# Giving experts' rows out in pages of 128, one tile at a time, in a two-block mixture-of-experts kernel

## The diff under test

`slot_in` has 47 x 128 rows, in pages of 128. A group is now one tile of both sequences (eight groups in place of four): whenever an expert's count passes into a new page, it gets the next free page (`new_pages`), so tile i is always at rows 128 i. TensorE makes the counts after each group. The choice of tile t is in step t + 5, its placing in step t + 6, its scatter behind that. The whole of `slot_in` is zeroed once, by one transfer, and the loads of the retention's weights follow the first modulation, both on the SyncE queue. The rows and columns of the second modulation are made in step 10, finished by VectorE in step 12 and repeated by TensorE behind the last placing. The expert steps use Silu on ScalarE in place of Tanh and one VectorE product. In the two last MLPs the low part of the hidden features goes from VectorE to GpSimd. The diff, cut to its core:

```diff
-PITCH = CAP + P
-SPARE_TILES = NT - 2 * B * T // P
-ROWS = E * PITCH + SPARE_TILES * P
+ROWS = NT * P
...
-    END = J + 7
+    GROUPS = tuple((t, 1) for t in range(J))
+    G = len(GROUPS)
+    LAST = [t + n - 1 for t, n in GROUPS]
+    CHOOSE, PLACE = 5, 6
+    END = J + 5
...
+            sp.wait_ge(rows_done, 2)
+            sp.wait_ge(cols_done, 1)
+            for name in ("w_qkvg", "w_o"):
+                full = lay0[name + "_raw"]
+                for k in range(full.shape[1]):
+                    sp.dma_start(full[:, k].rearrange("p (j n) -> p j n", j=J), a[name][:, :, k].rearrange("j p n -> p j n")).then_inc(raw_in, 16)
             sp.wait_ge(ready, 3)
-            for i in range(SPARE_TILES):
-                sp.dma_start(slot_in[E * PITCH + i * P:E * PITCH + (i + 1) * P, :], m["zeros"][:]).then_inc(padded, 16)
-            sp.wait_ge(loaded, 16 * n_loaded)
-            sp.wait_ge(pad_rows, 1)
-            for e in range(0, E, 2):
-                first = nc.sync.value_load(m["pad_row"][0:1, e:e + 1], min_val=0, max_val=ROWS - P)
-                sp.dma_start(slot_in[bass.ds(first, P), :], m["zeros"][:]).then_inc(padded, 16)
-            sp.wait_ge(padded, 16 * (SPARE_TILES + E))
+            sp.dma_start(slot_in.rearrange("(i p) d -> p i d", p=P), m["zeros"][:].unsqueeze(1).to_broadcast([P, NT, D])).then_inc(zeroed, 16)
             sp.wait_ge(scattered, 16 * 2 * B * J)
-            sp.wait_ge(tabled, 1)
             for i in range(NT):
                 if i >= AHEAD:
                     sp.wait_ge(e_xT.sem, e_xT.now(i - AHEAD))
-                first = nc.sync.value_load(lay0["table"][1:2, i:i + 1], min_val=0, max_val=ROWS - P)
-                sp.dma_start(m["xin"][i % AHEAD][:], slot_in[bass.ds(first, P), :]).then_inc(x_in[i % AHEAD], 16)
+                sp.dma_start(m["xin"][i % AHEAD][:], slot_in[i * P:(i + 1) * P, :]).then_inc(x_in[i % AHEAD], 16)
...
-                pool.wait_ge(slots_out.sem, slots_out.now(t // 2))
+                pool.wait_ge(slots_out.sem, slots_out.now(group(t)))
+                if t == 0:
+                    pool.wait_ge(zeroed, 16)
...
-                if 0 <= k - 8 < J:
-                    scatter(k - 8)
+                if 0 <= k - 7 < J:
+                    scatter(k - 7)
+            for t in range(END - 6, J):
+                scatter(t)
...
-            pool.wait_ge(rows_done, 4)
-            pool.wait_ge(cols_done, 2)
-            for name in ("w_qkvg", "w_o"):
-                full = lay0[name + "_raw"]
-                for k in range(full.shape[1]):
-                    pool.dma_start(full[:, k].rearrange("p (j n) -> p j n", j=J), a[name][:, :, k].rearrange("j p n -> p j n")).then_inc(raw_in, 16)
             at = 8
             for i in range(at):
                 store(i)
+            pool.wait_ge(rows_done, 4)
+            pool.wait_ge(cols_done, 2)
             pool.wait_ge(raw_in, 16 * (KC + HV // P))
...
+            def new_pages(g):
+                s = g % 2
+                limit, offset = m["limit"], m["offset"]
+                v.wait_ge(counts.sem, counts.now(g))
+                step(nc.vector.tensor_tensor(m["above"][:], CNT.unsqueeze(2).to_broadcast([P, E, E]), m["steps128"][:], ALU.is_gt))
+                step(nc.vector.tensor_reduce(m["pages"][:], m["above"][:], AX.X, ALU.add))
+                step(nc.vector.tensor_scalar(limit[1 - s][:], m["pages"][:], float(P), None, ALU.mult))
+                nc.vector.tensor_tensor(m["reach"][:], limit[1 - s][:], offset[s][:], ALU.add)
+                step(nc.vector.tensor_tensor(m["grown"][:], limit[1 - s][:], limit[s][:], ALU.subtract))
+                step(nc.vector.tensor_tensor_scan(m["ends"][:, g, :], m["ones"][:, 0:E], m["grown"][:],
+                                                  m["ends"][:, g - 1, E - 1:E] if g else 0.0, ALU.mult, ALU.add))
+                step(nc.vector.tensor_tensor(m["ahead"][:], m["ends"][:, g, :], m["reach"][:], ALU.subtract))
+                step(nc.vector.scalar_tensor_tensor(m["further"][:], m["grown"][:], 0.0, m["ahead"][:], ALU.is_gt, ALU.mult))
+                step(nc.vector.tensor_tensor(offset[1 - s][:], offset[s][:], m["further"][:], ALU.add))
+
             def place(g):
-                s = g % 2
-                value = lay0["slot_value"][:, :, g * GT:(g + 1) * GT]
+                s, n = g % 2, wide(g)
+                where, later = m["position"][s][:, 0:n], m["later"][s][:, 0:n]
+                value = lay0["slot_value"][:, :, GROUPS[g][0] * B:GROUPS[g][0] * B + n]
+                new_pages(g)
                 v.wait_ge(position.sem, position.now(g))
-                step(nc.vector.tensor_tensor(m["position"][s][:], PS(g), over_tiles(m["capacity"][:]), ALU.add))
+                nc.vector.tensor_tensor(where, PS(g), over_tiles(m["offset"][s][:], n), ALU.add)
+                step(nc.vector.tensor_tensor(later, PS(g), over_tiles(m["limit"][s][:], n), ALU.is_ge))
                 v.sem_inc(position_in.sem, 1)
+                step(nc.vector.tensor_tensor(later, later, over_tiles(m["further"][:], n), ALU.mult))
+                step(nc.vector.tensor_tensor(where, where, later, ALU.add))
                 for k, name in enumerate(("first", "second")):
-                    last = nc.vector.tensor_tensor(m["pick_" + name][s][:], chosen(k, g), m["position"][s][:], ALU.mult)
+                    last = nc.vector.tensor_tensor(m["pick_" + name][s][:, 0:n], chosen(k, g), where, ALU.mult)
                 step(last)
                 for k, name in enumerate(("first", "second")):
-                    last = nc.vector.tensor_reduce(value[:, k], m["pick_" + name][s][:], AX.X, ALU.add)
+                    last = nc.vector.tensor_reduce(value[:, k], m["pick_" + name][s][:, 0:n], AX.X, ALU.add)
                 step(last)
-                nc.vector.tensor_copy(keep["slot"][:, :, 2 * g:2 * g + 2, :].rearrange("p k t b -> p k (t b)"), value
-                                      ).then_inc(slots_out.sem, 1)
+                nc.vector.tensor_copy(keep["slot"][:, :, tokens(g), :].rearrange("p k t b -> p k (t b)"), value).then_inc(slots_out.sem, 1)
...
             def make_table():
-                v.wait_ge(counts, 1)
-                nc.vector.tensor_tensor(m["pad_row"][:], CNT, m["capacity"][:], ALU.add).then_inc(pad_rows, 1)
-                step(nc.vector.tensor_tensor(m["above"][:], CNT.unsqueeze(2).to_broadcast([P, E, E]), m["steps128"][:], ALU.is_gt))
...
+                step(nc.vector.tensor_scalar(flat(m["passed"][:]), flat(m["ends"][:]), m["row"][:], None, ALU.is_le))
+                step(nc.vector.tensor_tensor(m["passed"][:], m["passed"][:], over_tiles(m["worth"][:], G), ALU.mult))
+                nc.vector.tensor_reduce(m["numbers"][:, 0:1], flat(m["passed"][:]), AX.X, ALU.add).then_inc(numbers, 1)
                 v.wait_ge(numbers_turned, 1)
...
-                if k >= 7 and k % 2 and (k - 7) // 2 < G:
-                    place((k - 7) // 2)
-                if k == 10:
+                if k - PLACE in LAST:
+                    place(LAST.index(k - PLACE))
+                if k - CHOOSE in LAST:
+                    choose(LAST.index(k - CHOOSE))
+                if k == END - 1:
                     finish_rows(1)
-                if k == 11:
                     columns(1)
             make_table()
...
-                v.wait_ge(e_th.sem, e_th.now(i))
-                step(nc.vector.scalar_tensor_tensor(m["e_silu"][i % 2][:], m["e_th"][i % 2][:], 1.0, GU(i)[:, 0:FE], ALU.add, ALU.mult))
+                v.wait_ge(e_silu.sem, e_silu.now(i))
                 nc.vector.tensor_tensor(m["e_hid"][i % 2][:], m["e_silu"][i % 2][:], GU(i)[:, FE:2 * FE], ALU.mult).then_inc(e_hid.sem, 1)
...
-            picks = lay0["chosen"][:].rearrange("p k n e -> p (k n) e")
-            v.wait_ge(scattered, 16 * 2 * B * J)
-            step(nc.vector.tensor_tensor(picks, picks, lay0["move"][:].unsqueeze(1).to_broadcast([P, 2 * J * B, E]), ALU.mult))
-            step(nc.vector.tensor_reduce(m["moved"][:], picks, AX.X, ALU.add))
-            nc.vector.tensor_tensor(keep["slot"][:].rearrange("p k t b -> p (k t b)"), lay0["slot_value"][:].rearrange("p k n -> p (k n)"),
-                                    m["moved"][:], ALU.add)
...
-            act.wait_ge(ready, 3)
-            act.wait_ge(pad_rows, 1)
-            for e in range(1, E, 2):
-                first = nc.scalar.value_load(m["pad_row"][0:1, e:e + 1], min_val=0, max_val=ROWS - P)
-                act.dma_start(slot_in[bass.ds(first, P), :], m["zeros"][:]).then_inc(padded, 16)
...
-            def expert_tanh(i):
+            def expert_silu(i):
                 act.wait_ge(e_gu.sem, e_gu.now(i))
-                nc.scalar.activation(m["e_th"][i % 2][:], GU(i)[:, 0:FE], ACT.Tanh, scale=0.5).then_inc(e_th.sem, 1)
+                if i >= 2:
+                    act.wait_ge(e_hid.sem, e_hid.now(i - 2))
+                nc.scalar.activation(m["e_silu"][i % 2][:], GU(i)[:, 0:FE], ACT.Silu).then_inc(e_silu.sem, 1)
```

(181 more changed lines are left out.)

40 lines of the change are left out of this document (19 added, 21 removed).

## What the kernel has to compute

```python
x = L0_attn_x                                            # (2, 1024, 256)
mod = (silu(L0_c) @ L0_wmod).reshape(2, 6, 1, -1)         # first modulation
h = layernorm(x) * (1 + ca) + sa
x = x + ga * time_mix(h)                                  # shift, k/v, scan over time, output
h = layernorm(x) * (1 + cb) + sb
probs = softmax(h @ router_w)                             # 16 experts
w, idx = top_k(probs, 2); w = w / w.sum()
x = x + gb * sum_k w_k * (silu(h @ gate_w[idx_k]) * (h @ up_w[idx_k])) @ down_w[idx_k]
mod = (silu(L1_c) @ L1_wmod).reshape(2, 6, 1, -1)         # second modulation
...                                                       # retention with gated MLP, then a dequantised gated MLP
```

## Where the time went without the edit

| | us |
|---|---|
| median of three runs | 683.29 |
| the profiled execution's own time | 683.62 |
| its span | 681.8 |
| TensorE matmul busy in it | 571.0 (84%) |
| VectorE busy in it | 407.2 (60%) |
| scatter to `slot_in` on GpSimd, mean of one of 32 | 0.982, and 8.8 of issue idle in all |
| load of a tile from `slot_in`, issue to landing | 2.1 |
| from 120 to 140: granted TensorE clock | 0.50 |
| from 140 to 160: TensorE matmul busy, DMA share | 1.03, 0.96 |
| from 490 to 570: TensorE matmul busy | 80.0 |

### Profiler output for the unedited kernel

One profiled execution on the slowest core, in us unless ns is written; L12 is line 12 of the kernel. 1 busy time (PEld: TensorE's weight loads), 2 busy tenths in 40 slices (PEclk: granted clock), 3 DMA queues, 4 the chain that ended last, 5 costly groups with the idle time before them and its releaser, 6 DMA issues. The chain is left out here.

```text
span 681.8 us, 10334 instructions
## 1 busy us (share of the span) xinstructions
PE 571.0 (84%) x3374; PEld 479.9 (70%) x3374; DVE 407.2 (60%) x1131; ACT 254.5 (37%) x585; POOL 260.8 (38%) x353
## 2 busy tenths in 40 slices
PE   2878996706989923899999999975999998999996
PEld 2467764605768812688888888864888887888886
DVE  4745786322324416877887788752466776775754
ACT  1453331002535511444454545421545324333332
POOL 2211247470693337859888956420000000000000
PEclk9988886557979965899999999986999999999998
DMA  8971002185435423311221122002011020000000
GB/s 260 225 205 60 0 33 86 69 276 142 147 108 178 140 76 97 106 43 35 79 77 36 36 53 50 6 1 39 13 19 24 13 32 1 1 31 1 32 32 31
DMA packets 69492, 49.31 MB, mean 72 GB/s; under 512 B 48769, under 2 KB 63489, under 8 KB 69313
## 3 DMA queue, kind: packets, MB, share of 16 engines
q1 hardware_dynamic: 60768, 30.18, 17.2%
q0 software_dynamic: 5904, 16.65, 7.5%
q10 hardware_dynamic: 2768, 1.83, 1.0%
HBM read 32.12 MB, written 16.52 MB: 71 GB/s over the span
## 5 line engine op out<-in xcount | busy, mean ns | idle before, releaser
L1427 ACT CAST mlp_h_hi<-mlp_hid 128x512 fp32r<-128x512 f32 (+1 forms) x48 | 29.8, 620 | 47.1 <-DVE mlp_hid L1325 25.0
L730 DVE SCALAR_TENSOR_TENSOR front_e_silu<-front_e_th,bank 128x96 f32<-128x96 f32 x47 | 12.0, 255 | 57.7 <-ACT front_e_th L855 57.7
L1058 PE MATMUL bank<-w_exp,front_e_f 128*128 x188 | 44.3, 360 | 0.4
L1333 DVE TENSOR_TENSOR mlp_h_lo<-mlp_hid,mlp_h_hi 128x512 fp32r<-128x512 f32 (+1 forms) x48 | 33.0, 688 | 18.5 <-ACT mlp_h_hi L1427 18.5
L460 POOL DMA_DIRECT2D slot_out<-front_yout x47 | 25.8, 550 | 47.1 <-ACT front_yout L861 45.2
L1568 POOL DMA_INDIRECT ret_y<-slot_out,slot x32 | 34.5, 1078 | 16.2 <-POOLq L191 8.2
L110 PE MATMUL bank<-w_qkvg_hi,ret_f_hi 128*128 128x512 f32 x96 | 38.9, 405 | 0.6 <-DVE ret_f_lo L1691 0.6
L1268 POOL TENSOR_TENSOR mlp_ve<-mlp_mv,ln_eps 128x4 f32<-128x4 f32 x4 | 1.0, 260 | 98.0 <-DVE mlp_mv L254 98.0
L110 PE MATMUL bank<-mlp_f_hi,w_mlp_hi 128*128 128x512 f32 x88 | 36.1, 410 | 2.8 <-DVE mlp_f_lo L1301 2.8
L110 PE MATMUL bank<-w_qkvg_lo,ret_f_hi 128*128 128x512 f32 x96 | 38.1, 397 | 0.0
L110 PE MATMUL bank<-w_qkvg_hi,ret_f_lo 128*128 128x512 f32 x96 | 37.9, 395 | 0.0
(11 more groups left out here) (283 smaller groups left out, 1757.0 us busy)
## 6 DMA issues: line engine op xcount, KB each, us to landing
front_xin<-slot_in SPq DMA_DIRECT2D x47, 128.0 KB, 2.1
slot_out<-front_yout POOLq DMA_DIRECT2D x47, 128.0 KB, 2.2
ret_rope<-in_rope SPq DMA_DIRECT2D x8, 512.0 KB, 3.6
slot_in<-front_zeros SPq DMA_DIRECT2D x23, 128.0 KB, 4.2
x<-in_x SPq DMA_DIRECT2D x8, 256.0 KB, 8.4
out<-x SPq DMA_DIRECT2D x8, 256.0 KB, 2.3
w_exp<-in_w_gate SPq DMA_DIRECT2D x8, 192.0 KB, 4.2
w_exp<-in_w_up SPq DMA_DIRECT2D x8, 192.0 KB, 4.2
```

Of the source, the lines that this page charges most:

```text
L730: step(nc.vector.scalar_tensor_tensor(m["e_silu"][i % 2][:], m["e_th"][i % 2][:], 1.0, GU(i)[:, 0:FE], ALU.add, ALU.mult))
L1058: last = nc.tensor.matmul(GU(i)[:, 0:2 * FE], m["e_f"][i % 2][:, c, :], lay0["w_exp"][:, bass.ds(expert, 1), c * 2 * FE:(c + 1) * 2 * FE]. ...
L1333: nc.vector.tensor_tensor(m["h"][1][part, j, :], m["hid"][g % 2][part, :], f32(m["h"][0][part, j, :]), ALU.subtract).then_inc(h_lo.sem, 1)
L1427: nc.scalar.copy(m["h"][0][hidden(j), j, :], m["hid"][g % 2][hidden(j), :]).then_inc(h_hi.sem, 1)
```

## Measured

New time over old: 1.011, so slower.

The changed kernel takes 690.5 us (median of four runs, 689.29 to 691.51) against 683.42 us for the kernel before beside it: ratio 1.011, 95% interval 1.0087 to 1.0134, slower by 7.1 us. The profiled execution took 691.51 us, with a span of 689.7 us against 681.8.

What follows compares the result with a forecast made beforehand. VectorE was taken to limit the pipeline steps and TensorE the expert loop and last MLPs. 17.5 - 13.2 - 1 = 3.3 us slower, plus 1.5 us for TensorE's clock, gave 688 us, range 674 to 698.

Steps and rivals of the forecast that it cites:

- 17.5 + 1.5: Ahead of the last row numbers: 17.5 us later from added VectorE work, 1.5 us more for TensorE's lower clock.
- what lies behind them: From the last row numbers on: 13.2 us saved up to the first turned tile, 1 us in expert loop and MLPs.
- some 6 us of work in such a step: Pipeline before the expert tiles: VectorE busy about 6 us of an undisturbed 7.7 us step in the kernel before.
- 6.5 us of VectorE work for a tile: Changed pipeline, VectorE for each tile: choice 2.4 us, placing 1.9 us, pages 2.2 us, together 6.5 us.
- 12.5 us for a full step: Changed pipeline: a full step lasts about 12.5 us instead of 7.7 to 9.5, with VectorE as its limit.
- the way from the last row numbers to the first expert tile: Between pipeline and expert loop: 22.8 us shrinks to 9.6 us (four scatters, landing, load, turning), saving 13.2 us.
- The mis-sized term: Pipeline: TensorE, idle half of each step, may get the lower clock and make VectorE wait for counts; 1.5 us added.
- the clock's term: TensorE in the pipeline steps: a lower granted clock delays the counts VectorE needs, 1.5 us slower.
- 8 x (6.5 - 2.2): VectorE choice, placing and pages: 6.5 us a tile after the change, some 2.2 us a tile before it.
- The other mis-sized term: Expert loop and last MLPs, bound by TensorE: less VectorE work there buys little, 1 us of gain.
- The way to the other side: Pipeline: better overlap gives 10.5 us steps, row numbers at about 140 us, kernel 673 us; faster was given 0.32.

## Looking back

### Why the prediction was right, and where its terms were off

The forecast was 688 us, slower by 4.8 us in its sum; the change takes 690.5 us, slower by 7.1 us. The way there was right, more VectorE work ahead of the expert tiles that costs more than the shorter way behind it saves. That the total came so close is in part luck: in the profile the last row numbers came 7.7 us later than forecast (26.7 us of delay against 17.5 + 1.5), and what lies behind them gave 4.6 us more than forecast (18.8 against 14.2).

The main cause is VectorE's work for each group. Choosing, giving out pages and placing take 6.4 us on VectorE for a tile, in a pipeline whose steps took 7.7 us without a choice, with about 2.3 us of them idle on that engine (the forecast read some 6 us of work in such a step; the trace has 5.4); full steps now take 12.05 and 12.3 us. From 57 us to the last row numbers, which the last scatters wait for, VectorE is busy for 77.7 us where it had been busy for 50.7, and these row numbers come 26.7 us later. Two runs show the cause: with groups of two tiles and everything else as changed the kernel took 682.18 us, as before the change, and with 14.3 us of page work added it took 706.37 us, 15.9 us more.

- The forecast of 6.5 us of VectorE work for a tile and 12.5 us for a full step held: 6.4, and 12.05 to 12.3 us for the two full steps that waited little; the third, with a wait of 4.4 us in it, took 15.35.
- The forecast that the way from the last row numbers to the first expert tile falls by 13.2 us held: it fell by 14.2 us, from 23.0 to 8.8. The zeros are written early, the addresses are constant and the weight loads are out of the way, so that four scatters, one load and one turn are left; what each of the three is worth was not tried.
- The mis-sized term is what VectorE waits for ahead of the last row numbers. TensorE at its lower clock was to cost 1.5 us there, in the wait for the counts. The last row numbers were forecast for about 153.5 us, or 155 with that term, and came at 162.5. Between 57 and 165 us VectorE waited 6.4 us for the counts, where the kernel before waited 6.1, and 7.2 us for the exponential of the key, where the kernel before waited 1.9; this second wait the forecast did not have. With idle transposes in TensorE's gaps the granted clock from 120 to 140 us rose from 0.59 to 0.80, the wait for the counts fell to 2.5 us and the kernel was about 5 us faster (685.94 us), so the clock's term is worth about 5 us and not 1.5. The wait for the exponential stayed at 7.0 us in that run, so it is mostly the order of the work: TensorE now turns h behind the router and the counts, and ScalarE copies the turned h ahead of the exponential that VectorE waits for. Placing the exponential first took the longest such wait from 4.4 to 0.4 us, but what that is worth in time was not settled (690.13 us). The sum shows the same miss: the forecast let 8 x (6.5 - 2.2) = 34 us of added work become 19 us of delay, so some 15 us of it were to vanish in idle time. All waits of VectorE from 57 us to the last row numbers came to 24.4 us before and 18.6 us after, so about 6 us vanished.
- The other mis-sized term has the opposite sign: what comes behind the first expert tile was put at 1 us of gain and gave 4.6 us, 3.6 of it in the expert tiles. They took 81 to 82 us in the changed kernel and in every variant of it that was run, against 85.2 before; which of Silu, the constant addresses and the moved weight loads does it was not tried. The last 1.0 us lies behind the expert tiles, where the low parts moved to GpSimd; that move was not tried alone either.

The way to the other side that the forecast named, steps of 10.5 us by better overlap, did not come: the two full steps took 12.05 and 12.3 us, and VectorE alone was busy for 10.0 and 10.7 us of them.

### What to carry to other kernels

Before splitting a group to start its successor earlier, count what a group costs whatever its size: here a choice of one tile takes 2.3 us where a choice of two takes 3.0, and the pages 2.3 us for either. Eight groups of one tile thus cost about 51 us on VectorE (8 x 6.4), where four groups of two cost about 30 (4 x 7.4), on the engine that had little room. The saving behind the last group (14 us) was real and the time still rose; price both ends of the pipeline, and add what an engine that now idles loses in clock (here about 5 us). Splitting only the last group is the obvious next trial; it was not made here.

### What the runs showed of the hardware

On VectorE a dependent operation over 16 or 32 columns, with a wait for the one before it, mostly starts 0.20 to 0.23 us behind it (most last 0.17 to 0.19 us each); a neighbour without such a wait starts after 0.09 to 0.11 us. Between 16 and 32 columns the width hardly shows, so at these sizes the length of a chain counts more than its columns.

In a step of the changed kernel TensorE worked 5.26 of 13.0 us and was granted 0.50 there. The Trainium skill, "TensorE: Matmul & The Clock Gate", section "What's actually happening", says that the throttled clock is the default and that activity lifts it; the run with idle transposes agrees, with 0.80 in place of 0.59 from 120 to 140 us. The busy time alone does not tell the clock, though: in the kernel before, TensorE was busy for 8.53 of the 8.7 us from 112.0 to 120.7 and was granted 0.50 as well.

The subtraction of the low parts took 0.69 us on VectorE and takes 1.33 us on GpSimd, as the mean of 40 over 128 x 512 (1.34 us) and 8 over 64 x 512 (1.28 us):

```profile
L1268 POOL TENSOR_TENSOR mlp_h_lo<-mlp_hid,mlp_h_hi 128x512 fp32r<-128x512 f32 (+1 forms) x48 | 63.9, 1331 | 128.5 <-ACT mlp_h_hi L1435 128.5
```

That is 1.93 times as long. TensorE waited 0.7 us for it, once, and the two MLPs took no longer (211.5 us against 213.0). The Trainium skill, "GPSIMD Engine Reference", section "Elementwise — side-by-side cycle accounting", gives 1.96 times for an addition in f32 over 2048 columns; the trace agrees.

One transfer of zeros, 6016 KB from a broadcast tile, landed 20.1 us after its issue at 54.4 us, about 306 GB/s (6.16 MB in 20.1 us), and was done 15 us before the first scatter at 89.6 us.
